# Second router chosen in the step of its statistics, scatters in halves, and an output bias as a one-row product on TensorE

### What is the reference?

```python
def layernorm(x): return (x - mean(x)) / sqrt(var(x) + 1e-5)      # over the last axis

x = x + ssm(layernorm(x))       # x: (4, 1024, 128) float32; a scan with 16 states
x = x + moe(layernorm(x))       # first router and experts
x = x + conv(layernorm(x))
x = x + moe(layernorm(x))       # second router and experts

def conv(x):                    # D = 128, three streams of which two are used
    u = short_conv_of_3_taps(x @ w_in + b_in) + b_conv             # causal, per channel
    v = u[2] * u[0]
    v = causal_long_conv(v, filter) + v * filt_bias                # a Toeplitz product
    return (v * u[0]) @ w_out + b_out

def moe(x):                     # 4096 tokens, 8 experts, capacity C = 512 each
    logits = x @ Wr + br
    probs = softmax(logits); gate = max(probs); idx = argmax(probs)
    mask = one_hot(idx)
    pos = cumsum(mask, over tokens) * mask                         # place in the expert's queue
    keep = pos < C
    # per expert: relu(gate * x @ W1 + b1) @ W2 + b2, times gate, back to the token's row
```

### What was edited?

The four loops of `row_steps` are written out, with the order within a step changed. `choose` of a row moves from step b+3 to the end of step b+2, behind `gate_y` of the next row. GpSimd issues half a row's scatter, then the next row's inverse deviations, then the other half. The bias no longer is added to `x` by GpSimd: TensorE multiplies a row of ones by the bias row into the two output banks, behind the long convolution of the same row, and `output` accumulates on it. In the last two steps, `count` stands ahead of `output` and `place` ahead of `add`.

```diff
-    def scatter(self, pool, n):
+    def scatter(self, pool, n, first=0, end=BT):
...
-        for i in range(BT):
+        for i in range(first, end):
...
-    def bias(self, pool, b):
-        x = self.m["x"][:, b * BT:(b + 1) * BT, 0:D]
-        if b == 0:
-            pool.wait_ge(self.weights_in, self.n_weights)
-        need(pool, self.normal, (b + 1) * BT)
-        pool.tensor_tensor(x, x, self.b_out[:, :].rearrange("p (o d) -> p o d", o=1).broadcast_to([P, BT, D]),
-                           ALU.add).then_inc(self.biased, 1)
+    def bias(self, pe, b):
+        need(pe, self.u_done, min(2 * (b + 1) + 2, 2 * BATCH))
+        need(pe, self.x_done, b)
+        for h in range(2):
+            pe.matmul(bank(self.ps, self.OUT + h), self.one[:, :], self.b_out[:, :].rearrange("p (o d) -> p o d", o=1).broadcast_to([1, HT, D]),
+                      start=True, stop=False)
...
     def output(self, pe, b):
-        need(pe, self.z_done, b + 1)
-        need(pe, self.u_done, min(2 * (b + 1) + 2, 2 * BATCH))
-        need(pe, self.x_done, b)
+        pe.wait_ge(self.z_done, b + 1 + CREDIT)
         for i in range(BT):
...
-                             self.w_out[:, :], start=True, stop=True)
+                             self.w_out[:, :], start=False, stop=i % HT == HT - 1)
...
+        for k in range(BATCH + 3):            # tensor
+            if k < BATCH + 1:
+                step(k - 2, lambda b: conv.output(pe, b))
+                step(k, lambda b: conv.transpose(pe, b))
+                step(k, lambda b: conv.streams(pe, b))
+                step(k - 1, lambda b: conv.v_transpose(pe, b))
+                step(k - 3, lambda b: router.count(pe, second(b)))
+                step(k - 1, lambda b: conv.long_conv(pe, b))
+                step(k - 1, lambda b: conv.bias(pe, b))
+            else:
+                step(k - 3, lambda b: router.count(pe, second(b)))
+                step(k - 2, lambda b: conv.output(pe, b))
+            step(k - 2, lambda b: router.transpose(pe, second(b), conv.x_done, b + 1))
+            step(k - 2, lambda b: router.logits(pe, second(b)))
...
-        row_steps((lambda b: conv.taps(dve, b), 1), (convolved, 2),
-                  (lambda b: router.choose(dve, second(b)), 3),
-                  (lambda b: router.place(dve, second(b)), 3), (lambda b: conv.gate_y(dve, b), 1))
+        for k in range(BATCH + 3):            # vector
+            step(k - 1, lambda b: conv.taps(dve, b))
+            if k >= BATCH + 1:
+                step(k - 3, lambda b: router.place(dve, second(b)))
+            step(k - 2, lambda b: conv.add(dve, b))
+            step(k - 2, lambda b: router.statistics(dve, second(b)))
+            if k < BATCH + 1:
+                step(k - 3, lambda b: router.place(dve, second(b)))
+            step(k - 1, lambda b: conv.gate_y(dve, b))
+            step(k - 2, lambda b: router.choose(dve, second(b)))
...
-        row_steps((lambda b: conv.product(pool, b), 1), (lambda b: router.deviations(pool, second(b)), 2), (lambda b: router.scatter(pool, second(b)), 3),
-                  (lambda b: conv.bias(pool, b), 0))
+        for k in range(BATCH + 3):            # gpsimd
+            step(k - 1, lambda b: conv.product(pool, b))
+            step(k - 3, lambda b: router.scatter(pool, second(b), 0, HT))
+            step(k - 2, lambda b: router.deviations(pool, second(b)))
+            step(k - 3, lambda b: router.scatter(pool, second(b), HT, BT))
```

More of the change, by code:

```diff
@@ L895, in place @@
         dve.tensor_tensor(m["put"][:, q, :], m["offset"][:, :], token, ALU.add).then_inc(self.placed, 1)
-    def scatter(self, pool, n):
+    def scatter(self, pool, n, first=0, end=BT):
         m, q, b = self.m, n % 2, n % BATCH
-        need(pool, self.placed, n + 1)
-        for i in range(BT):
+        pool.wait_ge(self.placed, n + 1 + CREDIT)
+        for i in range(first, end):
             pool.indirect_dma_start(out=m["slots"][n // BATCH], out_offset=bass.IndirectOffsetOnAxis(m["put"][:, q, i:i + 1], 0),
@@ L1103, in __init__ @@
         self.w1, self.w2, self.w3 = sb("c_w1", [TAPS, FW]), sb("c_w2", [FW, FW]), sb("c_w3", [FW, D])
-        self.b1, self.b2, self.b_out = sb("c_b1", [FW, 1]), sb("c_b2", [FW, 1]), sb("c_b_out", [P, D])
+        self.b1, self.b2, self.b_out = sb("c_b1", [FW, 1]), sb("c_b2", [FW, 1]), sb("c_b_out", [1, D])
+        self.one = sb("one", [1, P])
         self.time0, self.filt_bias = sb("time0", [TAPS, 1]), sb("filt_bias", [P, 1])
@@ L1111, in __init__ @@
         self.weights_in, self.taps_out, self.taps_in = plan.dma_sem("c_weights_in"), plan.dma_sem("taps_out"), plan.dma_sem("taps_in")
-        self.cleared, self.rstd, self.v_done, self.biased = plan.sems("gpsimd", "c_cleared c_rstd c_v c_biased")
+        self.cleared, self.rstd, self.v_done = plan.sems("gpsimd", "c_cleared c_rstd c_v")
         self.mlp_psum, self.flip_psum, self.u_psum, self.y_psum, self.o_psum = plan.sems(
@@ L1127, in load @@
                  (self.row[:, 0, :], t["b_filt_bias"].rearrange("(o f) -> o f", o=1)),
-                 (self.w_out[:, :], t["b_w_out"]), (self.b_out[:, :], t["b_b_out"].rearrange("(o f) -> o f", o=1).broadcast_to([P, D])))
+                 (self.w_out[:, :], t["b_w_out"]), (self.b_out[:, :], t["b_b_out"].rearrange("(o f) -> o f", o=1)))
         self.n_weights = 16 * len(loads)
@@ L1144, in clear @@
         pool.memset(self.time0[:, :], 0.0)
+        pool.memset(self.one[:, :], 1.0)
         pool.memset(self.u[:, :, :, 0:self.PAD], 0.0).then_inc(self.cleared, 1)
@@ L1311, in add, with step @@
         need(dve, self.o_psum, b + 1)
-        need(dve, self.biased, b + 1)
         dve.tensor_tensor(x, x, by_tile(bank(self.ps, self.OUT, 2)), ALU.add).then_inc(self.x_done, 1)
         dve.drain()
+def step(b, of):
+    if 0 <= b < BATCH:
+        of(b)
 def row_steps(*steps):
@@ L1361, in _ @@
         experts.tensor(pe, 0)
[L1362 to L1366, removed]
+        for k in range(BATCH + 3):
[12 more added lines that the diff above has]
+            step(k - 2, lambda b: router.logits(pe, second(b)))
         experts.tensor(pe, 1)
@@ L1376, in _ @@
         conv.normalize(act, 0)
[L1377 to L1381, removed]
+        for k in range(BATCH + 3):
+            step(k - 3, lambda b: router.probabilities(act, second(b)))
+            step(k, lambda b: conv.copy(act, b))
+            step(k + 1, lambda b: conv.normalize(act, b))
+            step(k, lambda b: conv.take_streams(act, b))
+            step(k - 1, lambda b: conv.v_copy(act, b))
+            step(k, lambda b: conv.first_tap(act, b))
+            step(k - 2, lambda b: router.copy(act, second(b)))
         experts.scalar(act, 1)
@@ L1400, in fetched @@
             statistics(dve, m, 1, b).then_inc(conv.moments, 1)
-        def convolved(b):
-            conv.add(dve, b)
-            router.statistics(dve, second(b))
         for b in range(BATCH):
             fetched(b)
-        row_steps((lambda b: conv.taps(dve, b), 1), (convolved, 2),
-                  (lambda b: router.choose(dve, second(b)), 3),
-                  (lambda b: router.place(dve, second(b)), 3), (lambda b: conv.gate_y(dve, b), 1))
+        for k in range(BATCH + 3):
[8 more added lines that the diff above has]
+            step(k - 2, lambda b: router.choose(dve, second(b)))
         experts.vector(dve, 1)
```

### What did one profiled run look like?

One profiled execution on the slowest core, in us unless ns is written; L12 is line 12 of the kernel. 1 busy time (PEld: TensorE's weight loads), 2 busy tenths in 40 slices (PEclk: granted clock), 3 DMA queues, 4 the chain that ended last, 5 costly groups with the idle time before them and its releaser, 6 DMA issues.

```text
span 535.4 us, 5325 instructions
## 1 busy us (share of the span) xinstructions
PE 303.4 (57%) x1331; PEld 156.1 (29%) x1331; DVE 327.9 (61%) x769; ACT 229.5 (43%) x343; POOL 326.9 (61%) x233
## 2 busy tenths in 40 slices
PE   4978653667678669669610880036787394039400
PEld 2433210111213113138500550012565274025300
DVE  5386479999999999955510481073567945118500
ACT  2768973545555466321100780049455011048300
POOL 2132139899999999944774277644244865706772
PEclk9988865777987887785555796559999775559855
DMA  7003336600000000038123131050011202123100
GB/s 208 5 1 118 118 119 199 243 0 1 0 0 0 0 0 0 0 101 215 57 61 101 55 102 32 15 154 1 1 40 45 75 32 64 56 91 111 44 13 9
DMA packets 32148, 33.27 MB, mean 62 GB/s; under 512 B 5574, under 2 KB 25053, under 8 KB 32124
## 3 DMA queue, kind: packets, MB, share of 16 engines
q1 hardware_dynamic: 27228, 25.39, 16.0%
q0 software_dynamic: 4096, 6.90, 3.9%
q10 hardware_dynamic: 800, 0.71, 0.5%
HBM read 14.43 MB, written 20.19 MB: 65 GB/s over the span
## 4 chain that ended last, share of the span: by engine, by line
POOL 17%; issue 14%; PE 10%; DVE 5%; DMA 3%; ACT 3%; DVEq 2%; POOLq 0%; ACTq 0%; SPq 0%
POOL slots L901 7%; POOL out L1087 4%; POOL answers L1087 4%; PE ps L1285 2%; PE ps L1007 2%; PE ps L998 2%; PE ps L927 1%; PE ps L812 1%; POOL x L1263 1%; POOL c_v L1255 1%; PE ps L991 1%; DMA slots<-x,put 1%; DVEq L1314 1%; DVE stats L731 1%; DMA x<-answers 1%
## 5 line engine op out<-in xcount | busy, mean ns | idle before, releaser
L659 POOL TENSOR_TENSOR states<-states,c_rows 128x1024 f32<-128x1024 f32 x60 | 143.1, 2417 | 7.9 <-DVE states L674 7.9
L674 DVE TENSOR_TENSOR_SCAN states<-ps,inp 128x1024 f32<-128x1024 f32 x64 | 141.1, 2271 | 5.4 <-ACT ps L640 5.4
L640 ACT ACTIVATE ps<-ps,bias_p,scale_p 128x1024 f32<-128x1024 f32 x64 | 74.8, 1176 | 65.4 <-PE ps L570 65.0
L901 POOL DMA_INDIRECT slots<-x,put x64 | 63.0, 985 | 32.5 <-issue 18.3
L570 PE MATMUL ps<-stack,sel 96*128 (+1 forms) x128 | 48.3, 474 | 53.2 <-DVE states L674 46.9
L1087 POOL DMA_INDIRECT answers<-reply,home x32 | 31.9, 996 | 24.3 <-DVE reply L1074 15.5
L581 PE MATMUL ps<-states,red 128*32 128x512 f32 x256 | 46.3, 819 | 0.4 <-POOL states L659 0.4
L1087 POOL DMA_INDIRECT out<-reply,home x32 | 31.4, 982 | 24.2 <-DVE reply L1074 15.4
L1029 ACT ACTIVATE scaled<-rows 128x128 f32<-128x128 f32 x64 | 26.4, 485 | 31.7 <-DMA rows<-slots 31.7
L570 PEld LDWEIGHTS ps<-stack,sel 96*128 96x128 bf16 x128 | 9.1, 104 | 104.5 <-DVE states L674 67.6
L731 DVE BATCH_NORM_STATS2 stats<-x 128x6 f32<-128x128 f32 x96 | 19.7, 278 | 27.9 <-DMA x<-answers 27.5
(11 more groups left out here) (164 smaller groups left out, 599.9 us busy)
## 6 DMA issues: line engine op xcount, KB each, us to landing
slots<-zero SPq DMA_DIRECT2D x8, 528.0 KB
rows<-slots SPq DMA_DIRECT2D x16, 264.0 KB, 2.8
steps<-part SPq DMA_DIRECT2D x4, 768.0 KB, 3.2
stack<-steps SPq DMA_DIRECT2D x12, 256.0 KB, 4.1
x<-in_x SPq DMA_DIRECT2D x4, 512.0 KB, 6.5
answers<-x SPq DMA_DIRECT2D x4, 512.0 KB, 5.5
x<-answers SPq DMA_DIRECT2D x4, 512.0 KB, 5.9
out<-x SPq DMA_DIRECT2D x4, 512.0 KB, 3.2
```

Of the source, the lines that this page charges most:

```text
L640: act.activation(slot(u), slot(u), ACT.Exp, scale=m["scale_p"][:, group(u):group(u) + 1], bias=m["bias_p"][:, group(u):group(u) + 1]).then ...
L659: eng.tensor_tensor(h[:, u * SEQ:(u + 1) * SEQ], h[:, u * SEQ:(u + 1) * SEQ], c_rows[:, bass.ds(b * SEQ, SEQ)], ALU.mult).then_inc(done, 1)
L674: dve.tensor_tensor_scan(h[:, u * SEQ:(u + 1) * SEQ], slot(u), inp[:, bass.ds(b * SEQ, SEQ)], 0.0, ALU.mult, ALU.add).then_inc(scanned, 1)
L901: pool.indirect_dma_start(out=m["slots"][n // BATCH], out_offset=bass.IndirectOffsetOnAxis(m["put"][:, q, i:i + 1], 0), in_=m["x"][:, b * ...
```

### How fast was the old version?

| | before |
|---|---|
| time, median of 3 runs | 536.49 us (535.73 to 539.18) |
| profiled execution, its own time | 537.24 us |
| its span | 535.4 us |
| granted TensorE clock, mean of the span | 0.741 of full speed |
| busy: PE, DVE, ACT, POOL | 303.4, 327.9, 229.5, 326.9 us |
| L901 POOL, indirect DMA of the scatters (both routers) | 64, mean 985 ns |
| L743 POOL, power for the inverse deviations | 12, mean 1646 ns |
| L1263 POOL, the bias added to x, first of 4 | starts at 363.14 us, 2.36 us |

### Faster or slower?

Run time went up by 1.2%.

The changed kernel takes 544.87 us in the median of 10 runs, the kernel before 538.19 us in the median of 10 runs that were taken with it. The ratio is 1.0116 with a 95% interval of 1.0081 to 1.0151: slower by about 1.2%. I had forecast 538.7 us, which is 2.2 us above the 536.49 us of the page before, and a range up to 542.5 us; measured are 6.7 us between the two medians. One run of the changed kernel took 577.31 us at a much lower clock; it is left out of the ratio.

A forecast was written before the change was run, and what follows sets the result against it. GpSimd's last scatter issue was taken to bound the stage: 450.7 + 20.3 + 1.7 = 472.7 us against 470.0, less about 0.5 us for a higher clock, gives +2.2 us. Forecast 538.7 us, range 534.0 to 542.5 us.

The forecast's parts named there:

- the end is set by GpSimd's last scatter issue: On GpSimd: the stage ends when the last scatter is issued, so the end depends on when row 2 is placed.
- The product's own price: On TensorE, behind each long convolution: the bias product costs 1024 columns of float32, 1.99 us.
- The delays of the new order: In the row pipeline: row 3's taps some 10 us later, its product some 6 us later; stage end 472.7 against 470.0.
- the credit for the clock: On TensorE around 420 to 428 us: less idle time may return about 0.5 us by a higher clock.
- Row 2's first scatter: On GpSimd: row 2's choice ready at about 448 us, placement at 450.5, the last 16 issues counted from 450.7.
- the choice would also wait for deviations behind four scatters: In the step after row 2's taps: the choice waits for deviations that stand behind four scatters, 4 x 1.27 us.
- the price of what stands behind the product: Router's logits on TensorE: 2 us later per row; row 0's end at about 401.7 us instead of 399.7.
- putting the loss on the early choice: On VectorE: the choice before the next row's taps waits for logits; row 2's taps start at about 404.5 instead of 398.71.

### Why was the prediction wrong?

The main cause of the slowdown is that TensorE's granted clock is lower behind the one-row product. With the product spread over 128 partitions, the same instructions in the same place, the changed kernel took 539.87 us instead of 544.87 (ratio to the kernel before 1.0056 instead of 1.0116), and the router's logits of the first three rows took 5.96 us together instead of 8.71. With the old order kept and only the one-row product added, the kernel took 544.89 us (1.0131), as slow as the whole change; over 128 partitions in that order it took 538.36 us (1.0006), no slower than before. What is left of the loss, about half a per cent, comes with the new order: between the two kernels with 128 partitions the order, with the halved scatters, is the only difference (1.0006 and 1.0056). The two losses don't add up. With the one-row product, the new order costs nothing more (1.0131 in the old, 1.0116 in the new).

1. That the end is set by GpSimd's last scatter issue, and that nothing behind it moves, was right: from there to the end of the span it is 65.4 us before and 65.1 us after.
2. The product's own price, 1.99 us from the streams' rows, was right: 1.98 us measured.
3. The delays of the new order were sized rightly. I had row 3's taps some 10 us and its product some 6 us later and the pipeline, before the credit for the clock, +2.7 us. With the product over 128 partitions, where the logits run at nearly the full clock that I had assumed (2.06, 1.95 and 1.95 us), these taps started 10.2 us and this product 5.8 us later within the pipeline, and the stretch from its first inverse deviation to its last scatter issue was 119.4 us against 116.5: +2.9 us. Row 2's first scatter came 0.9 us later in it, where I had 0.7. That the choice would also wait for deviations behind four scatters held with the addition on GpSimd (2.64 us); in the changed kernel row 1's deviations were done at 426.86 us and its slow logits only at 428.14. With the bias still added on GpSimd and only the order changed, the kernel took 540.31 us (1.0057), so the order costs by itself.
4. The step that failed is the price of what stands behind the product. I took row 0's logits at their old 1.95 us, at full clock. Measured were 3.39, 2.74 and 2.58 us for the first three rows, and 3.58 us for the last as before. Behind row 1's product the clock fell to 0.51 of full speed about 2 us later, with TensorE busy for 3.48 of 3.50 us ahead of the product, 1.90 of 1.90 us in it and 1.22 of 2.00 us behind it. Against the same product over 128 partitions, the changed kernel is behind within the stretch by 0.8 us at the start of row 1's long convolution, 1.6 us at row 2's, 2.7 us at row 3's, 3.9 us at the end of row 2's logits and 4.2 us at the last scatter issue (123.5 and 119.4 us); the slower logits alone are 1.3, 0.8 and 0.6 us.
5. The credit of 0.5 us for a higher clock failed, too. Behind row 2's output TensorE stood idle for 6.6 us instead of 9.1, but the clock was at half for 17 us instead of 10, and with 128 partitions still for 10; row 3's long convolution took 4.97 us instead of 4.42.
6. The late choice of the old order does not shield against a slow product, as I had implied by putting the loss on the early choice: with only the one-row product added the next row's output stood behind the slow logits, and VectorE waited 3.26 us for it.

Not every fall of the clock is the product's. Read in windows of 0.25 us, the clock falls at 47.1 to 47.6 us into the stretch in the changed kernel and in all six others that were tried, among them the new order without any product and the one with the addition on GpSimd; only the kernel before keeps it. What the one-row product does there is twofold. The logits of row 0 start at 46.9 us and run into that fall, against 45.8 us with 128 partitions and 45.0 us with no product. And the clock comes back at 54.0 us (54.3 in the old order), against 50.7 to 51.0 us in the others. The 1.1 us from 45.8 to 46.9 come for the most part from an earlier fall, under row 0's output (30 to 34 us into the stretch), which stands in no trace with a 128-row product, but in those without a product as well. For rows 1 and 2 the picture is clean: their logits took 2.74 and 2.58 us with the one-row product (3.48 and 2.39 in the old order) and 1.95 us each in every other trace.

The Trainium skill, "TensorE: Matmul & The Clock Gate", section "What's actually happening", says that a monitor sets the clock by how busy the engine has been recently. Read as the busy time of the profile, this doesn't agree with the traces here: the one-row and the 128-row product are equally long and TensorE is equally busy in them, and yet the clock falls within the logits of rows 1 and 2 behind the one and not behind the other. By that rule alone, with TensorE busier than before, the sum would be my 538.7 us; what the traces show behind one partition makes it 544.9 us.

The same section says that the monitor's window doesn't start anew with the kernel, so that the places of its changes vary. The traces don't refute it: the fall at 47.1 to 47.6 us varies by 0.5 us between them. And around 370 us the clock dips to about 0.5 in each of the kernels tried and in the changed one, and not in the trace of the kernel before, though up to there the order of TensorE's work is the same in all; it moved nothing that set the end (row 0's product on GpSimd started 19.2 us into the stretch before and 18.9 us with the order alone changed). Each trace is one execution, so the size of the effect is best taken from the timed runs, where both orders show it: 0.6% in the new order (1.0116 against 1.0056) and 1.25% in the old (1.0131 against 1.0006).

What stays open: why the kernel before keeps the clock where all the others lose it, and how the effect grows between one and 128 partitions; neither was tried. Nor was it settled which part of the new order's half per cent belongs to the halved scatters and which to the earlier choice.

### What carries over to other kernels?

Price work on TensorE with what it does to the clock of the work behind it, and not only with its own duration: a product over one partition, 2 us in its own row and issued four times, here cost another 4.2 to 8.5 us in the work that followed, against the same product over 128 partitions. Where a bias must enter by a product, give it all partitions (a table of 1/128, or a one and zeros): it took 1.88 instead of 1.98 us here, and the logits behind it took at most 2.08 us for the first three rows instead of up to 3.48. When a cost moves to an engine that "has room", follow what stands behind it in that engine's list; here it was the chain that set the end.

### What did the runs show of the hardware?

- A float32 product of 1 x 128 by 1 x 512 takes as long as one of 128 x 128 by 128 x 512 (588 and 592 ns for one record), but the clock behind them differs: it fell from 2.4 to 1.2 GHz within the logits of rows 1 and 2 behind the former (2.74 and 2.58 us) and not behind the latter (1.95 us each).
- Zeros in 127 of the 128 partitions of one operand change nothing: ratio 1.0053 against 1.0056 and row 0's logits at 2.08 us against 2.06.
- Even with 128 partitions the clock was at half under row 1's output (0.52 from 401.1 to 404.4 us) with TensorE busy for all of it. The busy share of a window doesn't tell its clock.
